# Turning a pair bias on TensorE instead of through DRAM, in an attention and long-convolution kernel

**Trace summary.** One profiled execution on the slowest core, in us unless ns is written; L12 is line 12 of the kernel. 1 busy time (PEld: TensorE's weight loads), 2 busy tenths in 40 slices (PEclk: granted clock), 3 DMA queues, 4 the chain that ended last, 5 costly groups with the idle time before them and its releaser, 6 DMA issues.

```text
span 1446.6 us, 47793 instructions
## 1 busy us (share of the span) xinstructions
PE 1355.0 (94%) x12336; PEld 1230.7 (85%) x12336; DVE 1204.9 (83%) x4322; ACT 1159.4 (80%) x3687; POOL 1129.1 (78%) x1925
## 2 busy tenths in 40 slices
PE   4545899999999999999999999999999999999996
PEld 1212799999999999999999999999999999999985
DVE  3301699999999999999999999999999999999984
ACT  1213888888888888888888888898888988888882
POOL 0001688888898888988889888889888898888983
PEclk8865999999999999999999999999999999999998
DMA  9987688898888888888988889888888888888873
GB/s 357 360 278 227 154 175 186 183 183 189 178 185 186 182 186 182 181 188 183 183 189 175 189 183 184 188 176 186 183 183 189 180 182 185 182 187 181 180 155 51
DMA packets 187237, 276.11 MB, mean 191 GB/s; under 512 B 24144, under 2 KB 126416, under 8 KB 185168
## 3 DMA queue, kind: packets, MB, share of 16 engines
q1 hardware_dynamic: 184672, 272.13, 84.0%
q10 hardware_dynamic: 2544, 3.74, 0.9%
HBM read 122.09 MB, written 19.46 MB: 98 GB/s over the span
## 4 chain that ended last, share of the span: by engine, by line
PE 88%; DMA 7%; POOL 2%; ACT 1%; issue 1%; SPq 1%; DVE 1%; ACTq 0%; POOLq 0%; DVEq 0%
PE C_bank L207 19%; PE T_bank L433 15%; PE C_bank L212 11%; PE S_bank L409 9%; PE A_bank L448 8%; PE A_bank L421 6%; PE C_bank L228 6%; PE A_bank L228 6%; PE A_bank L460 6%; DMA pair_sb<-in_pairT 6%; PE A_bank L384 1%; PE C_bank L384 1%; POOL PR L947 1%; SPq L239 1%; ACT PR L610 1%
## 5 line engine op out<-in xcount | busy, mean ns | idle before, releaser
L947 POOL TENSOR_SCALAR PR<-PR,inv_sum 128x256 f32<-128x256 f32 x1024 | 510.9, 516 | 122.6 <-DVE inv_sum L798 119.7
L610 ACT ACTIVATE PR<-PR,neg_max 128x256 f32<-128x256 f32 x1024 | 511.1, 505 | 20.7 <-DVE neg_max L789 15.2
L789 DVE CUSTOM_DVE_ANT_0 PR<-S_bank,PB 128x256 f32<-128x256 f32 x1024 | 380.7, 417 | 111.8 <-DMA PB<-pb_dram 67.1
L433 PE MATMUL T_bank<-ident_sb,PR 128*128 128x128 f32 x2048 | 269.9, 274 | 4.0 <-POOL PR L947 2.1
L207 PE MATMUL C_bank<-TXS,XS 128*128 128x256 f32 x1152 | 262.1, 317 | 7.6 <-ACT XS L648 6.2
L207 PE MATMUL C_bank<-TYS,US 128*128 128x256 f32 x1152 | 254.7, 311 | 3.2 <-ACT U L655 2.9
L433 PEld LDWEIGHTS T_bank<-ident_sb,PR 128*128 128x128 f32 x2048 | 229.0, 141 | 8.5 <-POOL PR L947 7.0
L624 ACT COPY PT<-T_bank 128x512 f32<-128x512 f32 x384 | 213.2, 590 | 24.5 <-PE T_bank L433 24.5
L409 PE MATMUL S_bank<-STACK 128*128 128x256 f32 x1024 | 194.7, 302 | 9.8 <-DVE neg_max L789 8.1
L610 ACT ACTIVATION_READ_ACCUMULATOR PR<-PR,neg_max 128x1 f32 x1024 | 197.3, 193 | 0.0
L207 PEld LDWEIGHTS C_bank<-TXS,XS 128*128 128x128 f32 x1152 | 176.9, 192 | 9.6 <-issue 8.6
(11 more groups left out here) (69 smaller groups left out, 2653.3 us busy)
## 6 DMA issues: line engine op xcount, KB each, us to landing
STACK<-QKS SPq DMA_DIRECT2D x1016, 128.0 KB, 2.4
TP<-filters_dram SPq DMA_DIRECT2D x192, 256.0 KB, 5.0
pair_sb<-in_pairT SPq DMA_DIRECT2D x16, 2048.0 KB, 10.3
XT<-in_xT SPq DMA_DIRECT2D x64, 256.0 KB, 5.5
XR<-in_x SPq DMA_DIRECT2D x64, 256.0 KB, 4.7
out<-OUT SPq DMA_DIRECT2D x64, 256.0 KB, 4.9
pb_dram<-pb_stage ACTq DMA_DIRECT2D x64, 32.0 KB
W<-in_w SPq DMA_DIRECT2D x4, 256.0 KB, 12.9
```

What stands on the lines that cost most here:

```text
L433: last = nc.tensor.transpose(T_bank[h % 2][:, j * L + b * P:j * L + (b + 1) * P], PR[:, h, b, j * P:(j + 1) * P], ident_sb[:, :])
L610: nc.scalar.activation(PR[:, h, b, :], PR[:, h, b, :], ACT.Exp, bias=neg_max[:, h, b:b + 1], scale=-1.0, accum_out=row_sum[:, h, b:b + 1]) ...
L789: nc.vector.tensor_tensor_reduce(out=PR[:, h, b, :], in0=S_bank[h % 2][:, b * L:(b + 1) * L], in1=PB[:, h, b, :], scale=-1.0, scalar=3.0e3 ...
L947: nc.gpsimd.tensor_scalar(PR[:, h, b, :], PR[:, h, b, :], inv_sum[:, h, b:b + 1], 1.0, ALU.mult, ALU.mult).then_inc(norm_done, 1)
```

**Starting point.**

| what | value |
|---|---|
| median of 3 runs | 1450.02 us |
| the profiled execution | 1448.43 us, span 1446.6 us |
| PE busy over the span | 1355.0 us, 94% |
| DVE, ACT, POOL busy | 83%, 80%, 78% |
| share of the chain that ended last | PE 88%, DMA 7% (6% are pair loads) |
| data moved | 276.11 MB, mean 191 GB/s |

**Task.**

```python
q, k, v = msa @ Wq + bq, msa @ Wk + bk, msa @ Wv + bv      # 8 heads of 32
scores = einsum('bnihd,bnjhd->bnhij', q, k) / sqrt(32)
pb = transpose(pair @ Wpb + bpb, (0, 3, 1, 2))             # pair: 256 x 256 x 128 -> 8 x 256 x 256
attn = softmax(scores + pb[:, None], axis=-1)
x = layernorm(msa + (attn @ v) @ Wo + bo)
for layer in (1, 2, 3):                                    # hx, hy: small sine networks and a decay
    x = irfft2(rfft2(x) * rfft2(outer(hx, hy))) + x * bias
```

**Change tried.**

- The host lays the pair tensor out with i innermost, in an order (half of i, j, i within the half), and it is loaded in 32 chunks of 1 MB into four buffers.
- TensorE multiplies a chunk into one bank (four products, side by side in groups of 32 partitions), ScalarE evicts it with the bias, TensorE transposes the 128 x 512 tile in four 128 x 128 pieces, one chunk behind the products, and ScalarE copies the 8 useful columns of each group into `PB`. The DRAM tensor, its stores and its three loads are gone.
- The identity matrix is loaded ahead of the first chunk, the weights one by one between chunks 4 to 7, the other constants after, and the first image's stacks on the SyncE queue between the last chunks. The load of the second image's transpose waits, as before, for the split of the first, now after chunk 20.
- The first maxima wait for half of the chunks for each half of the rows.

```diff
-PAIR_ROWS = 16
+CHUNK = 8 * L
+CHUNKS = L * L // CHUNK
+CHUNK_J = CHUNK // P
+BUFFERS = 4
...
-            load_pair(0, 0)
-            load_pair(1, 1)
+            sp.dma_start(ident_sb[:, :], ident).then_inc(ident_loaded, 16)
+
+            def next_pair(chunk):
+                wait(sp, pb_mm, chunk - BUFFERS + 1)
+                load_pair(chunk % BUFFERS, chunk)
+
+            for chunk in range(0, BUFFERS):
+                next_pair(chunk)
             for which in range(4):
                 sp.dma_start(W[:, which, :, :], w[which].rearrange("(k p) d -> p k d", p=P)).then_inc(const_loaded, 16)
+                next_pair(BUFFERS + which)
...
-            load_pairs(0)
-            sp.wait_ge(xts_ready, 2)
-            load_xt(1)
-            with sp.Fori(1, half) as g:
-                load_pairs(g)
-            load_pb(0, 0, P, CHUNKS // 2)
-            with sp.Fori(half, late) as g:
-                load_pairs(g)
-            load_pb(1, 0, P - 2 * PAIR_ROWS, CHUNKS - 2)
-            load_pb(1, P - 2 * PAIR_ROWS, 2 * PAIR_ROWS, CHUNKS)
-
+            for chunk in range(BUFFERS + 4, CHUNKS):
+                next_pair(chunk)
+                if chunk == 12:
+                    load_x(0)
+                    sp.dma_start(brow_sb[:, :, :], bass.AP(tensor=brow.tensor, offset=brow.offset,
+                                                           ap=[[0, P], [D, 3], [1, D]])).then_inc(brow_loaded, 16)
+                if chunk == 20:
+                    sp.wait_ge(xts_ready, 2)
+                    load_xt(1)
+                if chunk == CHUNKS - 4:
+                    stack(sp, 0, 0)
+                if chunk == CHUNKS - 2:
+                    stack(sp, 0, 1)
...
+            def pair_bias(chunk):
+
+                pe.wait_ge(pair_loaded[chunk % BUFFERS], 16 * (chunk // BUFFERS) + 16)
+                wait(pe, pb_copied, chunk - 1)
+                for c in range(4):
+                    last = nc.tensor.matmul(T_bank[chunk % 2][32 * c:32 * c + 32, :], wpb_sb[:, :],
+                                            pair_sb[chunk % BUFFERS][:, 512 * c:512 * (c + 1)], start=True, stop=True)
+                last.then_inc(pb_mm, 1)
+
+            def turn_bias(chunk):
+
+                if chunk < 0:
+                    return
+                pe.wait_ge(pb_copied, chunk + 1)
+                wait(pe, pb_ready, chunk - 1)
+                for t in range(4):
+                    last = nc.tensor.transpose(TURN_BANKS[chunk % 2][:, t * P:(t + 1) * P],
+                                               pb_stage[:, chunk % 2, t * P:(t + 1) * P], ident_sb[:, :])
+                last.then_inc(pb_turned, 1)
+
+            def pair_chunks(first, last):
+                for chunk in range(first, last):
+                    pair_bias(chunk)
+                    turn_bias(chunk - 1)
...
+            pair_chunks(0, 2)
+            filter_layer(1)
+            pair_chunks(2, 7)
+            filter_layer(2)
+            pair_chunks(7, 12)
+            filter_layer(3)
+            pair_chunks(12, 18)
...
+            pair_chunks(18, 19)
             values(0)
+            pair_chunks(19, 21)
             next_q(1)
-            with pe.Fori(4, L // PAIR_ROWS // 2) as g:
-                pair_chunk(g, False)
-            pe.wait_ge(pb_copied, 2 * (L // PAIR_ROWS))
+            pair_chunks(21, CHUNKS)
+            turn_bias(CHUNKS - 1)
...
+            def turned(chunk):
+
+                if chunk < 0:
+                    return
+                act.wait_ge(pb_turned, chunk + 1)
+                b, j = divmod(chunk * CHUNK_J, L)
+                nc.scalar.copy(PB[:, :, b, j:j + CHUNK_J].rearrange("p h (c t) -> p t c h", c=4),
+                               TURN_BANKS[chunk % 2][:, :].rearrange("p (t c e) -> p t c e", t=4, c=4)[:, :, :, 0:H])\
+                    .then_inc(pb_ready, 1)
...
-            dve.wait_ge(pb_loaded, 16 * 3)
...
                 for b in range(B):
+                    if isinstance(n, int) and n == 0 and h == 0:
+                        dve.wait_ge(pb_ready, (b + 1) * (CHUNKS // B))
```

More of the change, by code:

```diff
@@ L45, in build @@
     filters_dram = nc.dram_tensor("filters_dram", (LAYERS, P, PAD), fp32, kind="Internal").ap()
-    pb_dram = nc.dram_tensor("pb_dram", (H, L, L), fp32, kind="Internal").ap()
     with ExitStack() as ctx:
@@ L78, in build @@
         taps = sb("taps", [P, LAYERS, PAD])
-        pair_sb = [sb(f"pair_sb{u}", [P, PAIR_ROWS * L]) for u in range(2)]
-        pb_stage = [sb(f"pb_stage{u}", [P, 2, 512]) for u in range(2)]
+        pair_sb = [sb(f"pair_sb{u}", [P, CHUNK]) for u in range(BUFFERS)]
+        pb_stage = sb("pb_stage", [P, 2, 512])
         PB = sb("PB", [P, H, B, L])
@@ L116, in build @@
         C_bank = [bank("C_bank0"), bank("C_bank1")]
-        PAIR_BANKS = (T_bank, (A_bank[1], C_bank[1]))
+        TURN_BANKS = (A_bank[1], C_bank[1])
+        ident_loaded = sem("ident_loaded")
         const_loaded = sem("const_loaded")
+        brow_loaded = sem("brow_loaded")
         filt_loaded = sem("filt_loaded")
@@ L130, in build @@
         filt_stored = sem("filt_stored")
-        pair_loaded = [sem("pair_loaded0"), sem("pair_loaded1")]
+        pair_loaded = [sem(f"pair_loaded{u}") for u in range(BUFFERS)]
         pb_mm = sem("pb_mm")
         pb_copied = sem("pb_copied")
-        pb_stored = [sem("pb_stored0"), sem("pb_stored1")]
-        pb_loaded = sem("pb_loaded")
+        pb_turned = sem("pb_turned")
+        pb_ready = sem("pb_ready")
         xt_loaded = sem("xt_loaded")
@@ L253, in load_pair @@
             def load_pair(u, chunk):
-                sp.dma_start(pair_sb[u][:, :], pairT[:, bass.ds(chunk * (PAIR_ROWS * L), PAIR_ROWS * L)])\
+                sp.dma_start(pair_sb[u][:, :], pairT[:, chunk * CHUNK:(chunk + 1) * CHUNK])\
                     .then_inc(pair_loaded[u], 16)
@@ L268, in _ @@
                 sp.dma_start(dst[:, :], src).then_inc(wpb_loaded, 16)
-            load_pair(0, 0)
-            load_pair(1, 1)
+            sp.dma_start(ident_sb[:, :], ident).then_inc(ident_loaded, 16)
[4 more added lines that the diff above has]
+                next_pair(chunk)
             for which in range(4):
                 sp.dma_start(W[:, which, :, :], w[which].rearrange("(k p) d -> p k d", p=P)).then_inc(const_loaded, 16)
-            for dst, src in ((bcol_sb, bcol), (ident_sb, ident), (cbias_sb, cbias)):
+                next_pair(BUFFERS + which)
@@ L274, in _ @@
+            for dst, src in ((bcol_sb, bcol), (cbias_sb, cbias)):
                 sp.dma_start(dst[tuple(slice(None) for _ in src.shape)], src).then_inc(const_loaded, 16)
-            sp.dma_start(brow_sb[:, :, :], bass.AP(tensor=brow.tensor, offset=brow.offset,
-                                                   ap=[[0, P], [D, 3], [1, D]])).then_inc(const_loaded, 16)
             load_xt(0)
[L278 to L295, removed]
@@ L390, in _ @@
             pe.wait_ge(wpb_loaded, 32)
[L391 to L394, removed]
+            pe.wait_ge(ident_loaded, 16)
+            pair_chunks(0, 2)
[5 more added lines that the diff above has]
+            pair_chunks(12, 18)
             pe.wait_ge(xts_ready, 2)
@@ L551, in sine, with pair_bias, pair_chunks @@
                 nc.scalar.activation(hid[:, :, :], arg[:, :, :], ACT.Sin).then_inc(filt_sin, 1)
[L554 to L567, removed]
-            act.wait_ge(wpb_loaded, 32)
-            for stage in range(3):
-                sine(stage)
-                pair_chunk(stage, stage == 0)
+            def pair_bias(chunk):
+                act.wait_ge(pb_mm, chunk + 1)
+                nc.scalar.activation(pb_stage[:, chunk % 2, :], T_bank[chunk % 2][:, :], ACT.Identity,
+                                     bias=bpb_sb[:, 0:1]).then_inc(pb_copied, 1)
+            def turned(chunk):
[6 more added lines that the diff above has]
+                    .then_inc(pb_ready, 1)
+            def pair_chunks(first, last):
+                for chunk in range(first, last):
+                    pair_bias(chunk)
+                    turned(chunk - 1)
+            act.wait_ge(wpb_loaded, 32)
+            sine(0)
+            pair_chunks(0, 5)
+            sine(1)
+            pair_chunks(5, 10)
+            sine(2)
+            pair_chunks(10, 14)
             act.wait_ge(filt_step, 1 + 3 * 9 + LAYERS)
@@ L576, in _ @@
                 act.dma_start(filters_dram[layer], taps[:, layer, :]).then_inc(filt_stored, 16)
-            act.wait_ge(const_loaded, 16 * 8)
+            act.wait_ge(const_loaded, 16 * 6)
             nc.scalar.mul(bq_scaled[:, :], bcol_sb[:, 0, :], SCALE).then_inc(bq_ready, 1)
-            pair_chunk(3, False)
+            pair_chunks(14, 18)
             def copy_q(n):
@@ L597, in _ @@
             copy_k(0)
[L598 to L602, removed]
+            pair_chunks(18, CHUNKS - 4)
             nc.scalar.activation(exp_first[:, :], bpb_sb[:, :], ACT.Exp)
+            pair_chunks(CHUNKS - 4, CHUNKS)
+            turned(CHUNKS - 1)
             def exps(n, h):
```

(7 more changed lines are left out.)

**Estimate beforehand.** The prediction took the prologue to be bound by loads: last chunk near 105 us plus a tail of about 5 starts the maxima at 110 instead of 137, 27 us less, plus 1 for stacks, giving 1422 us, range 1412 to 1436.

**Outcome.** The edit saved 1.3% of the run time.

The changed kernel took 1434.18 us (median of 4 runs, 1430.81 to 1436.82) beside 1451.55 us of the kernel before (4 runs, 1447.93 to 1458.28): 17.4 us less, ratio 0.9874 with the 95% interval 0.9831 to 0.9917. A second set on another occasion gave 1433.63 us (1429.94 to 1434.88) beside 1450.28, ratio 0.9879 (0.9859 to 0.9899). Single executions of one kernel lie 5 to 10 us apart, so one trace alone does not give the gain.

A forecast was written before the change was run, and what follows sets the result against it.

The forecast's parts named there:

- The window bound by loads: Prologue up to the first row maximum at 136.89 us: bound by its loads, with 364 GB/s falling to 284 and 282.
- The reason of the slow window: Window 60 to 100 us: slowed by small-piece DRAM copy, about 2 MB each way, and load queue's wait for first image's split.
- The last chunk near 105 us: End of the pair loads: some 38 MB at 364 GB/s take 104 us, so the last chunk lands near 105.
- The tail of about 5 us: Last chunk to first maxima: products 1.9 us, eviction 0.7, four transposes 1.2, a copy near 0.5, and hops.
- The clock of TensorE: TensorE in the prologue: added work was expected to raise its low clock, with four buffers absorbing the lag.
- The strongest way to a slower kernel: Prologue: clock stays low, 32 chunks take 134 us, loop begins near 152, kernel about 1465 us; slower given 0.03.
- All of it on the path: First maxima of the second half at 110 instead of 137 us; all 27 us kept, the channel loop being untouched.
- The first image's q and k stacks, loaded earlier, worth 1 us: Prologue: the stacks come somewhat earlier too, worth 1 us.

**Why the prediction was right on the direction and too large on the gain.**

The forecast was 1422 us with a range of 1412 to 1436 and faster at 0.95. The kernel took 1434.18 us: inside the range, near its slow end, 17.4 us gained where 28 were forecast. That it falls inside the range is in part luck, as nothing in the forecast's reasons let the lead shrink on its way through the loop, and it shrank.

**The main cause.** Loads of the pair tensor that no longer stop for want of a free buffer, and a shorter way from the last chunk to the first row maxima. The last chunk reached TensorE at 108.5 us instead of 124.9, and the first maxima followed after 4.5 us instead of 12.0, so the loop over the images began 23.9 us earlier. With two buffers instead of four and nothing else altered, the changed kernel took 1453.96 us beside 1450.28 of the kernel before: its loads moved 309 GB/s from 20 to 60 us where four buffers moved 406, its last chunk came at 133.8 us, and the whole gain was gone although the DRAM copy was gone too. Taken alone in the kernel before, the removed DRAM copy (bias left out) gave a ratio of 0.9933 and first maxima 11.5 us earlier; a TensorE order that consumes two more chunks before the projections of the first images gave 0.9954 and 8.0 us; both together gave 0.9888 and 15.8 us. The change had 23.9 us at the first maxima and 0.9874 in time: the 8.1 us that it has over those two edits are not seen in time. Four buffers of 1 MB are shown to be needed only beside two of 1 MB, which hold half the bytes: the kernel before with those two edits kept its two buffers of 2 MB and took 1434.26 us.

**The window bound by loads.** It was forecast that the prologue waits for its loads and that these run below what they can. That held: the rate from 60 to 100 us rose from 284 to 372 GB/s.

**The reason of the slow window.** The forecast put it down to the small pieces of the DRAM copy and to the load queue, which waits for the split of the first image (a step that prepares its transposed input for the projections). The second half was wrong: that split was done at 24.8 us. The first was a small part: with the copy taken out of the kernel before, the window from 60 to 100 us moved 304 GB/s instead of 284. The order of TensorE was the large one. It was in the projection chain from 64.3 to 75.3 us with a full buffer ready from 66.9 us, the load in flight landed at 74.1, and the next was issued only at 79.1, so the rate fell to 2 GB/s in one slice of 3.5 us. Letting TensorE take two chunks first removed the hole, and the window moved 360 GB/s.

**The last chunk near 105 us.** From 38 MB at 364 GB/s, 104 us. It came at 108.5. By then 367 GB/s had been moved on the mean, nearly the rate of the term, and some 39.8 MB (367 GB/s x 108.5 us) instead of 38: the 4 us are the bytes. But that the mean rate fits is luck. It was 406 GB/s from 20 to 60 us, and a steady pace of 2.48 us a chunk would have ended at 97.3 us; the last four chunks came 4.6 to 7.2 us apart, at 264 GB/s with full load engines, while loads of q and k stacks and of filter matrices ran beside them. Holding the later of these until the last chunk had landed brought it to 105.4 us, 3 us earlier; the earlier ones no run moved, so their share is argued and not shown. The Trainium skill, page "DMA: Bandwidth & Descriptors", section "Issuing engines are not separate DMA queues", says that transfers from all issuing engines share the same 16 DMA engines and interleave. The wider spacing of chunks beside the stacks agrees as to the interleaving; all of these loads were issued by SyncE, so of several issuing engines it shows nothing.

**The tail of about 5 us.** It was 4.5. The transposes were sized by a wrong reading: 290 ns is the mean length of one, but they overlap, and the 128 of that row took 19.3 us together, 0.15 us each. In the change four of them took 0.66 us at a granted clock of 1.00 and some 1.1 us at half. The forecast had 1.2 us for the tail, which ran at half clock, so little was lost by it there. The copy into `PB` took 0.38 us, not 0.5.

**The clock of TensorE.** The forecast said that more work would raise it and that the buffers would absorb the rest. It rose from 0.81 and 0.71 to 0.90 and 0.91 in the two windows, and a chunk with its transposes cost 1.7 us against 2.48 us of load. The strongest way to a slower kernel, a clock that stays low over 32 chunks, did not occur, though the clock did fall to 0.50 for the last three chunks. It was also priced too high: by the measured lengths a chunk costs 1.93 + 1.1 = 3.0 us at half clock and not 4.2, so 32 chunks would be some 97 us and not 134 (an estimate from these two lengths).

**All of it on the path.** This is the step that failed: "27 us less, all on the path, since the channel loop behind it is untouched". The lead was 23.9 us at the first maxima, still 23.2 at the attention products of image 50 and 18.4 at those of image 63, and 13.5 at the end. Late in the loop, from 1130 to 1260 us, the filter matrices took up to 6.6 us from issue to landing in the trace of the change and up to 5.6 before, and GpSimd and ScalarE sat idle for them for 14.5 us instead of 10.1. But only some 2 of the 4.8 us were lost in that stretch; of the loss behind it no cause was found. In the drain, the stretch from image 63's attention products to the end, the granted clock fell to 0.50 some 25 us before the end instead of some 10, and the same work took 4.9 us longer. A second trace of the changed kernel lost 9.5 us of its lead, where the first had lost 10.4. But the long drain of some 38 us also came in the kernel before with only the order edited, and in the one with only the DRAM copy removed, and a short one of 31.4 us in the changed kernel with the late loads held. So it is not the transposing on TensorE that makes the long drain. Whether the changed kernel meets it more often than the one before stays open, as each has few traces. The loop, too, was longer in every altered kernel than in the one trace of the kernel before. The medians, 16.7 and 17.4 us apart, say that some 7 us of the 24 are lost. Why they are lost is open.

**The first image's q and k stacks, loaded earlier, worth 1 us.** Nothing of it was seen: the lead at the first image's attention products was 23.9 us, the same as at the maxima.

**What to carry to other kernels.**

Where a stretch is bound by loads, look for the slices in which the load engines idle and ask who holds the buffers: here TensorE kept a full buffer waiting from 66.9 us while it worked through a chain with other engines. In this kernel halving the buffers cost 20 us, and dropping the DRAM copy alone gained 7.5. Size the buffers so that the loads outlast the consumer's longest detour, and try to keep loads that are not needed yet out of the last chunks (3 us there in one trace, no gain in time shown). A lead gained in a prologue need not reach the end: compare traces image by image to the end before it is booked. And take the cost of pipelined instructions from the busy time of the group over its count, not from the mean length of one.

**What the runs showed of the hardware that was not expected.**

- Chunks of the same 1 MB moved 309 GB/s with two buffers and 406 with four (20 to 60 us), though a single load took 5.6 us from issue to landing with two and 9.5 with four (medians). The Trainium skill, page "DMA: Bandwidth & Descriptors", section "Bandwidth", advises DMAs of 1 MiB or more for 75% of the peak and lists 341 GB/s for 1 MB, measured with DMAs issued by GpSimd; here SyncE issued them, and how many could be in flight moved the rate to either side of that figure.
- The drain of the same code took 31.4 to 33.6 us in three traces and 37.9 to 38.6 in five, by when the clock fell from full to half (2.4 to 1.2 GHz). The window of 10 us in which it fell in the changed kernel had TensorE busy for 6.7 us, and the one ahead of it for 8.5; in the kernel before, windows with 6.3 and 6.5 us busy were granted 1.00 throughout. The Trainium skill, page "TensorE: Matmul & The Clock Gate", Part 1, says that the gate's timing does not start with the kernel and that its changes vary from run to run; two lengths would fit that, but no kernel here was traced with both.
- Four fp32 transposes of 128 x 128 took 0.66 us at the full granted clock and 1.09 to 1.12 us at half.
- Beside 16 transfers of 128 KB from one on-chip tile to another, three filter matrices and an image, the load engines stayed full (share 1.04) while the rate fell from 409 to 264 GB/s.
